# Thought steps: small row block held still in four column groups, weights moved past it

### What is the reference?

```python
def _L1_ffn_ref(x, ...):
    EPS = 1e-06
    K_STEPS = 4
    x_norm = layer_norm(x, in_gamma, in_beta)
    thought = x_norm[:, -1, :] @ agg_w + agg_b
    for _ in range(K_STEPS):
        t = layer_norm(thought, pn_gamma, pn_beta)
        t = jax.nn.gelu(t @ d1_w + d1_b, approximate=False)   # 256 x 1024
        thought = thought + (t @ d2_w + d2_b)                 # 1024 x 256
    broadcast = (thought @ bc_w + bc_b)[:, None, :]
    gate = jax.nn.sigmoid(x @ gate_w + gate_b)
    out = x + gate * broadcast
    return layer_norm(out, out_gamma, out_beta)

x = x + _L1_ffn_ref(_layernorm(x, axis=-1), ...)
```

### What does the change do?

The four rows, padded to 32 columns, become the stationary operand of `d1_w`'s products, four times side by side in TensorE's columns (`tile_position=(0, g * 32)`), and the weights move past them: 8 products of 256 columns for d1, and 8 for d2, each set in four column groups. `hidden` then is 128 x 256 (group by column) and needs two transposes and a copy before d2; d2's four partial sums are copied and added by one more product with a 0/1 matrix. `pn_gamma` and `pn_beta` move from two VectorE passes into the ScalarE copy behind the transpose, `d2_b` is added to `thought` ahead of the products. The chain's first rows are now loaded from `x` at the stage's start and normalized twice, before `Norm` writes its tiles and before TensorE transposes them; the loads are ordered to match. The bias `d1_b` is laid out for the new shape by one transpose and two products.

```diff
+        if between:
+            between()
...
             @block.sync
             def _(sp):
-                for name, to in weights.items():
-                    sp.dma_start(to[:], dram[name].rearrange("(c p) n -> p c n", p=P)).then_inc(loaded, 16)
...
-                sp.wait_ge(norm.xn_done, TT)
-                sp.dma_start(last_x[:], m.x_n[P - 1:P, 1:TT:2, :]).then_inc(last_loaded, 16)
+                sp.dma_start(last_x[:], m.x[P - 1:P, 1:TT:2, :]).then_inc(last_loaded, 16)
...
+                for n, name in enumerate(small_names):
+                    sp.dma_start(small[:, n, :], dram[name].partition_broadcast(B)).then_inc(first_loaded, 16)
+                load("agg_w", first_loaded)
+                sp.dma_start(pick[:], dram["pick"]).then_inc(first_loaded, 16)
+                sp.dma_start(d1_columns[:], dram["d1_b"]).then_inc(first_loaded, 16)
+                load("d1_w", loaded)
+                for n, name in enumerate(("pn_gamma", "pn_beta")):
+                    for c in range(DC):
+                        sp.dma_start(pn[:, n, c:c + 1], dram[name].rearrange("(c p u) -> c p u", p=P, u=1)[c]).then_inc(loaded, 16)
+                load("d2_w", loaded)
+                load("gate_w", loaded)
+                load("bc_w", loaded)
...
-                norm.tensor(pe)
-                norm.ready(pe)
-                pe.wait_ge(loaded, 16 * n_loads)
...
+                pe.wait_ge(first_loaded, 16 * n_first)
                 turn(0)
                 project(weights["agg_w"])
+                pe.transpose(active_bank[0:chunks, 0:P], d1_columns[:], m.ident[:]).then_inc(bias_turned, 1)
+                norm.tensor(pe)
+                pe.wait_ge(bias_turned, 2)
+                pe.wait_ge(cleared, 2)
+                for i in range(span // P):
+                    last = pe.matmul(parts_bank[:, i * P:(i + 1) * P], to_group[:, i, :, :].rearrange("c g r -> c (g r)"), d1_rows[:],
+                                     start=True, stop=True)
+                last.then_inc(bias_spread, 1)
+                norm.ready(pe)
+                pe.wait_ge(loaded, 16 * n_loads)
                 for n in range(STEPS1):
                     turn(1 + n)
-                    for j in range(chunks):
-                        for c in range(DC):
-                            last = pe.matmul(hidden_bank[:, j * B:(j + 1) * B], weights["d1_w"][:, c, j * P:(j + 1) * P],
-                                             rows_t[:, c, :], start=(c == 0), stop=(c == DC - 1))
+                    for c in range(DC):
+                        for g in range(groups):
+                            last = pe.matmul(hidden_bank[g * ROWS:(g + 1) * ROWS, 0:span], rows_t[:, c, :],
+                                             weights["d1_w"][:, c, g * span:(g + 1) * span], start=(c == 0), stop=(c == DC - 1),
+                                             tile_position=(0, g * ROWS))
                     last.then_inc(hidden_ready, 1)
                     pe.wait_ge(active_done, n + 1)
+                    for i in range(span // P):
+                        last = pe.transpose(active_bank[:, i * P:(i + 1) * P], active[:, i * P:(i + 1) * P], m.ident[:])
+                    last.then_inc(active_turned, 1)
+                    pe.wait_ge(active_kept, n + 1)
+                    for i in range(span // P):
+                        for g in range(groups):
+                            last = pe.matmul(parts_bank[g * ROWS:(g + 1) * ROWS, 0:D], active_t[:, i, g * ROWS:(g + 1) * ROWS],
+                                             weights["d2_w"][:, g * span // P + i, :], start=(i == 0), stop=(i == span // P - 1),
+                                             tile_position=(0, g * ROWS))
+                    last.then_inc(parts_ready, 1)
+                    pe.wait_ge(parts_kept, n + 1)
                     pe.wait_ge(product_read, n + 1)
-                    for j in range(chunks):
-                        last = pe.matmul(row_bank[0:B, 0:D], active[:, j, :], weights["d2_w"][:, j, :],
-                                         start=(j == 0), stop=(j == chunks - 1))
-                    last.then_inc(product_ready, 1)
+                    pe.matmul(row_bank[0:B, 0:D], sum_of[:], parts[:], start=True, stop=True).then_inc(product_ready, 1)
                     gate_products(step_tiles(n))
...
+                act.wait_ge(bias_spread, 1)
+                act.copy(d1_b[:], parts_bank[:, 0:span]).then_inc(bias_spread, 1)
+                act.wait_ge(loaded, 16 * n_loads)
                 for n in range(STEPS1):
-                    keep_turn(1 + n)
+                    act.wait_ge(turned, n + 2)
+                    for c in range(DC):
+                        last = act.activation(rows_t[:, c, 0:B], turn_bank[:, c * B:(c + 1) * B], ACT.Identity, bias=pn[:, 1, c:c + 1],
+                                              scale=pn[:, 0, c:c + 1])
+                    last.then_inc(turn_kept, 1)
                     act.wait_ge(hidden_set, n + 1)
                     act.activation(active[:], hidden[:], ACT.Gelu).then_inc(active_done, 1)
+                    act.wait_ge(active_turned, n + 1)
+                    act.copy(active_t[:], active_bank[:, 0:span].rearrange("p (i q) -> p i q", i=span // P)).then_inc(active_kept, 1)
+                    act.wait_ge(parts_ready, n + 1)
+                    act.copy(parts[:], parts_bank[:, 0:D]).then_inc(parts_kept, 1)
...
-                    link(dve.tensor_scalar(rows[:], of[:], moments[:, 0:1], rstd[:], ALU.subtract, ALU.mult))
-                    link(dve.tensor_tensor(rows[:], rows[:], small[:, gamma, :], ALU.mult))
-                    dve.tensor_tensor(rows[:], rows[:], small[:, beta, :], ALU.add).then_inc(rows_set, 1)
+                    return dve.tensor_scalar(rows[:], of[:], moments[:, 0:1], rstd[:], ALU.subtract, ALU.mult)
+
+                def first_rows():
+                    link(dve.tensor_reduce(sum_of[:], m.ident[:].rearrange("p (g r) -> p r g", r=ROWS)[:, 0:B, :], AX_X, ALU.add))
+                    dve.wait_ge(last_loaded, 16)
+                    link(norm_rows(0, last_x, Norm.EPS))
+                    dve.wait_ge(first_loaded, 16 * n_first)
+                    link(norm_rows(1, rows, eps))
+                    link(dve.tensor_tensor(rows[:], rows[:], small[:, IN_GAMMA, :], ALU.mult))
+                    dve.tensor_tensor(rows[:], rows[:], small[:, IN_BETA, :], ALU.add).then_inc(rows_set, 1)
+
+                norm.vector(dve, between=first_rows)
...
                 for n in range(STEPS1):
-                    norm_rows(1 + n, thought, PN_GAMMA, PN_BETA)
+                    norm_rows(2 + n, thought, eps).then_inc(rows_set, 1)
+                    link(dve.tensor_tensor(ahead[:], thought[:], small[:, D2_B, :], ALU.add))
                     if n:
                         gate_sums(step_tiles(n - 1))
                     dve.wait_ge(hidden_ready, n + 1)
+                    dve.tensor_tensor(hidden[:], hidden_bank[:, 0:span], d1_b[:], ALU.add).then_inc(hidden_set, 1)
                     dve.wait_ge(product_ready, n + 2)
-                    dve.tensor_tensor(delta[:], row_bank[0:B, 0:D], small[:, D2_B, :], ALU.add).then_inc(product_read, 1)
+                    dve.tensor_tensor(thought[:], row_bank[0:B, 0:D], ahead[:], ALU.add).then_inc(product_read, 1)
                     dve.wait_ge(product_read, n + 2)
-                    link(dve.tensor_tensor(thought[:], thought[:], delta[:], ALU.add))
```

More of the change, by code:

```diff
@@ L151, in tile, with vector @@
         return self.banks[t % 2][:, 0:D].rearrange("p (c q) -> p c q", c=DC)
-    def vector(self, dve):
+    def vector(self, dve, between=None):
         m = self.m
@@ L1478, in thought_stage @@
     B = BATCH
-    IN_GAMMA, IN_BETA, AGG_B, PN_GAMMA, PN_BETA, D2_B, BC_B = range(7)
-    small_names = ("in_gamma", "in_beta", "agg_b", "pn_gamma", "pn_beta", "d2_b", "bc_b")
+    ROWS = 32
+    groups = P // ROWS
+    span = HIDDEN1 // groups
+    IN_GAMMA, IN_BETA, AGG_B, D2_B, BC_B = range(5)
+    small_names = ("in_gamma", "in_beta", "agg_b", "d2_b", "bc_b")
     GATE_B, OUT_GAMMA, OUT_BETA = range(3)
@@ L1486, in thought_stage @@
                    "gate_w": st.sbuf("gate_w", [P, DC, D])}
-        d1_b = st.sbuf("d1_b", [P, chunks])
+        d1_columns = st.sbuf("d1_columns", [P, chunks])
+        d1_rows = st.sbuf("d1_rows", [chunks, P])
+        to_group = st.sbuf("to_group", [chunks, span // P, groups, ROWS])
+        d1_b = st.sbuf("d1_b", [P, span])
+        pn = st.sbuf("pn", [P, 2, DC])
         small = st.sbuf("small", [B, len(small_names), D])
@@ L1492, in thought_stage @@
         thought = st.sbuf("thought", [B, D])
+        ahead = st.sbuf("ahead", [B, D])
         stats = st.sbuf("stats", [B, 6])
@@ L1497, in thought_stage @@
         rows = st.sbuf("rows", [B, D])
[L1498 to L1501, removed]
+        rows_t = st.sbuf("rows_t", [P, DC, ROWS])
+        sum_of = st.sbuf("sum_of", [P, B])
+        hidden = st.sbuf("hidden", [P, span])
```

(82 more changed lines are left out.)

### Where does the old version spend its time?

How to read it: one execution, slowest core, us unless ns; L and a number is a source line. 1 busy time by engine, 2 the same in 40 slices (tenths; PEclk the granted TensorE clock), 3 DMA queues, 4 the chain that set the end, 5 groups by cost and what they waited for, 6 DMA issues and landing times. The chain is left out here.

```text
span 2401.0 us, 43052 instructions
## 1 busy us (share of the span) xinstructions
PE 2100.3 (87%) x12466; PEld 1744.0 (73%) x12466; DVE 1583.6 (66%) x4455; ACT 1217.1 (51%) x3017; POOL 778.6 (32%) x1123
## 2 busy tenths in 40 slices
PE   5799978598999997859999988888858999996999
PEld 3555556476889995538999977777647999995887
DVE  6687848784777876267777876211147778885665
ACT  4788842274666664026666641332215666662333
POOL 4433312110333331022333217777732332211221
PEclk9777789889999998669999988999988999997999
DMA  2157020101221111000000013878850000004431
GB/s 62 42 112 190 0 88 1 54 12 44 73 72 50 70 66 56 1 24 21 20 17 16 13 44 116 253 242 243 245 173 29 16 17 20 20 1 114 118 107 51
DMA packets 135297, 175.06 MB, mean 73 GB/s; under 512 B 44212, under 2 KB 101540, under 8 KB 132488
## 3 DMA queue, kind: packets, MB, share of 16 engines
q1 hardware_dynamic: 124104, 141.33, 20.1%
q0 software_dynamic: 10656, 29.11, 3.9%
q10 hardware_dynamic: 416, 3.15, 0.3%
HBM read 156.62 MB, written 36.83 MB: 81 GB/s over the span
## 5 line engine op out<-in xcount | busy, mean ns | idle before, releaser
L2311 DVE COPY l2f_x_t<-bank 128x256 f32<-128x256 f32 x111 | 47.1, 425 | 219.0 <-PE bank L2046 219.0
L634 ACT ACTIVATE l1a_prob<-l1a_masked,l1a_shift,l1a_q_scale 128x512 f32<-128x512 f32 x128 | 104.4, 816 | 79.8 <-DVE l1a_shift L688 78.8
L634 ACT ACTIVATE l2a_prob<-l2a_masked,l2a_shift 128x512 f32<-128x512 f32 x128 | 92.7, 725 | 79.8 <-DVE l2a_shift L692 77.1
L634 ACT ACTIVATE l3a_prob<-l3a_masked,l3a_shift 128x512 f32<-128x512 f32 x128 | 92.8, 725 | 79.4 <-DVE l3a_shift L692 76.7
L1173 ACT ACTIVATE l0a_prob<-bank,l0a_shift 128x496 f32<-128x496 f32 (+1 forms) x256 | 122.6, 552 | 2.4 <-DVE l0a_shift L1197 2.3
L2189 POOL DMA_INDIRECT l2f_y_rows<-l2f_y,l2f_target x111 | 110.3, 994 | 33.8 <-issue 25.6
L2184 POOL DMA_INDIRECT l2f_x_rows_of<-l2f_x_rows,l2f_table x111 | 108.7, 979 | 37.2 <-issue 23.2
L2058 PE MATMUL bank<-l2f_x_t,l2f_w 128*128 128x128 f32 x888 | 120.0, 279 | 0.0
L2147 ACT COPY l2f_y<-bank 128x256 f32<-128x256 f32 x111 | 41.3, 372 | 150.5 <-DMA l2f_y_rows<-l2f_y,l2f_target 131.4
L1192 DVE TENSOR_REDUCE l0a_top<-bank 128x1 f32<-128x496 f32 (+1 forms) x256 | 90.3, 412 | 34.5 <-PE bank L1131 34.3
L2058 PEld LDWEIGHTS bank<-l2f_x_t,l2f_w 128*128 128x128 f32 x888 | 110.9, 196 | 0.1
(11 more groups left out here) (563 smaller groups left out, 7566.0 us busy)
## 6 DMA issues: line engine op xcount, KB each, us to landing
l2f_w<-w_rows SPq DMA_DIRECT2D x111, 304.0 KB
l1a_side<-rms SPq DMA_DIRECT2D x16, 1024.0 KB, 4.8
w_rows<-in_l2f_w SPq DMA_DIRECT2D x4, 2048.0 KB
l2f_in_block<-l2f_y_rows SPq DMA_DIRECT2D x8, 768.0 KB, 6.4
l3f_raw<-in_l3f_w SPq DMA_DIRECT2D x24, 256.0 KB, 3.8
l3f_mix<-shares SPq DMA_DIRECT2D x16, 384.0 KB, 3.5
l2f_w_rest<-in_l2f_w SPq DMA_DIRECT2D x111, 48.0 KB
w_rows<-in_l2f_w SPq DMA_DIRECT2D x8, 512.0 KB
```

The lines of the kernel that those rows point to most:

```text
L634: act.activation(prob[:, unit, :], masked[:, unit, :], ACT.Exp, bias=shift[:, unit:unit + 1], scale=q_scale[:, slot, t:t + 1] if qk_norm e ...
L2311: dve.tensor_copy(x_t[:, b % 2, :], turn_bank[b % 2][:, 0:D]).then_inc(x_kept, 1)
```

### How long did it take before?

| | |
|---|---|
| time, median of 3 runs | 2403.39 us (2403.37 to 2404.02) |
| the profiled execution's own time | 2402.78 us |
| its span | 2401.0 us |
| busy: PE / PE weight loads / DVE / ACT / POOL | 87% / 73% / 66% / 51% / 32% |
| first load of the thought stage issued | 938.92 us |
| transfers of 3.3 MB in the stage | landing from about 940 to 949.5 us, at up to 423 GB/s |
| last rows fetched: issued, first use by DVE | 947.76, 952.82 us |
| `thought` of the first product complete; first, second step's product read | 958.6; 976.14 us, and 16.5 to 17 us from then on |
| last step's product read | 1024.78 us |
| granted TensorE clock, 953 to 957.6; 957.6 to 977; 977 to 994; 994 to 1010; 1010 to 1027 us | 0.50; 0.54; 0.80; 0.68; 0.70 |
| DVE add, 128 x 256 / 4 x 256 float32 | 0.40 / 0.41 us |
| ACT on 128 x 256 float32 (copy, Sigmoid), mean | 0.37 to 0.40 us |
| ACT table load for Gelu, once | 1.28 us |

### What did the forecast say?

The prediction took the steps as a latency-bound serial chain. Minus 20.5 us over four steps and minus 5.5 us at the start made minus 26 us: 2377 us, range 2368 to 2387.

### Did it help?

The kernel now needs 1.3% less time.

The changed kernel takes 2371.63 us (median of 4 runs: 2371.47, 2371.57, 2371.69 and once 2376.1) against 2403.7 us of the kernel before beside it: a ratio of 0.9872, 95% interval 0.986 to 0.9884. The profiled execution took 2371.69 us, its span is 2369.9 us against 2401.0 us.

The account below looks back on a forecast made before the run.

Parts of the forecast that it names:

- its 1.9 us a set: TensorE, each step's d1 or d2 set: eight products in overlapping column groups should take about 1.9 us.
- The step: Each of four serial steps: from 16.7 us to 11.6 us, minus 5.1 each, 20.5 us in all.
- 16.7 less 5, 4.3 and 1.3 us: A 16.7 us step: d1 products lose about 5, d2 products 4.3, VectorE's gamma, beta and delta passes 1.3 us.
- 3.3 us of additions: Added per step: wider ScalarE work and bias add 0.6, transposes and copy 1.2, partial-sum copy 0.45, summing product 1.05 us.
- a clock that might stay at 0.50: TensorE with less work: gate products take 3.5 us, not 1.99, delaying the next transpose by about 1 us.
- The start: Stage start: rows no longer wait for tiles; first d1 products near 956.6 instead of 962.07 us, minus 5.5 us.
- transfers end near 950 to 951 us and not bind: Loads at the stage's start: they end near 950 to 951 us and do not delay the first d1 products.
- The tile transposes: TensorE at the stage's start: 4.75 us of transposes behind the agg product, ending near 955.5 us.
- Groups one after another: TensorE's sets: no overlap, 6.5 to 7 us each, step about 20.5 us, 2412 us in all; slower overall 0.03.
- table between Identity and Gelu: ScalarE in the steps: table swaps at 1.28 us a load take back up to 10 us, still faster; no separate chance.

### Why was the prediction right, and where its sizes were off?

Measured were 2371.6 us, minus 32 us, against a forecast of 2377 us (2368 to 2387), minus 26 us. The way, and the reason given for it, were right. Two terms had the wrong size, the steps' too small and the start's too large, and the errors partly hid each other.

- **The main cause: products in four column groups overlap, and each step's two sets of products shrink.** In the profile before, the d1 products took 5.3 to 7.0 us and the d2 products 5.1 to 6.5 us of a step of 15.1 to 16.8 us; after, either set takes 1.07 us at the upper clock and 1.94 us at the lower. With these products alone put back, the kernel took 2397.2 us, 25.6 us more by the medians, and in the profiled executions the four steps took 23.2 us more. With the d2 products alone set into one column group, same shapes and number, their set took 3.64 us where the d1 set beside it took 1.07 us, and the kernel 2383.0 us. The forecast took the overlap from layer 0's attention, where 32 such records took 3.63 us, and its 1.9 us a set was met at 1.94 us, at the lower clock there too (granted 0.52 and 0.50). The Trainium skill (TensorEngine Tiling (Array Packing), Theoretical Speedup) gives up to 4 times for a small dimension of 32 or less; here 3.64 / 1.07 = 3.4 times.

- **The step was mis-sized: 11.6 us forecast, 9.14 us measured.** The terms that the forecast lists were right: 16.7 less 5, 4.3 and 1.3 us, plus 3.3 us of additions, is 9.4 us. It went on with "10.5 to 11 us", for which it lists no term, and raised that to 11.6 us for a clock that might stay at 0.50, with longer gate products. On the mean of four steps the d1 set lost 5.0 us and the d2 set 4.2 us; what left VectorE was worth 1.1 us, net of the longer ScalarE pass, by the run with the products put back; and the additions, as what is left of the difference, come to 3.3 us. The clock stayed at 0.50 for the first step alone: the three intervals between readings took 8.92, 8.47 and 10.02 us at granted clocks of 0.89, 1.00 and 0.75, where the kernel before had 0.77, 0.69 and 0.69. So the four steps, from the first d1 products to the last reading, lost 27.7 us (62.7 to 35.0) and not 20.5. Steps wholly at 0.50, in two variants that leave the steps' work as it is, took 12.2 and 12.3 us, so that 11.6 us was near for the clock it assumed. With extra products in TensorE's waits three steps ran at 1.00 and took 8.48 us each.

- **The start was over-sized: minus 5.5 us forecast, minus 2.8 measured.** The forecast had the transfers end near 950 to 951 us and not bind, and the first d1 products at 956.6 us; they started at 958.67 us. First, the transfers landed at 955.6 us, and VectorE, done with the agg product's result at 951.1 us, waited 4.46 us for them. The small loads were put first, so the large ones are issued later (first d1 weights at 942.47 instead of 939.36 us, the first load of the stage at 938.31 instead of 938.92). That this made the transfers late, by some 3.7 us, is read off these rows; no run tried the order of loads alone, and leaving out four loads of 4 bytes a partition moved the last landing by 0.87 us, less than the 1.1 us by which variants with all loads differ. Second, the forecast had no time for what stands behind the bias products on TensorE. The tile transposes ended at 955.5 us, as forecast, but the bias products ended at 956.64 us, and the transposes of the rows with their ScalarE pass took another 1.09 us. By these rows, and as an estimate, the first d1 products could not have started before about 957.7 us even with the transfers in time: the wait for them cost about 0.9 us of the 2.1 us, the missing term the rest. With the rows' chain put back behind the tiles, but the rows loaded early from x, the first step began 0.07 us later, still behind the last transfer. So starting the chain with the four rows alone brought next to nothing. What is left of the gain is 2.45 us ahead of the first step's statistics, where the rows are no longer fetched by a DMA behind the tiles, for which VectorE had sat idle 7.2 us, and 0.34 us between these and the d1 products, where the two passes are gone and a longer ScalarE pass has come.

- **Behind the steps, not foreseen:** plus 1.9 us behind the last step, where the gate products took 3.78 us at the lower clock instead of 1.99, and minus 1.9 us in the next stage's start, where the granted clock was 1.00 instead of 0.86 and 0.72. They happened to cancel.

- **The rivals.** Groups one after another would have given 6.5 to 7 us a set; the trace shows 1.07 to 1.94. ScalarE loaded no table between Identity and Gelu: in the steps one load stands, 1.28 us, behind the first Identity pair and beside the first d1 products.

- **The sum:** -0.6 ahead of the stage, -2.8, -27.7, +1.9, -1.9: -31.1 us of the span, where the forecast had -5.5 and -20.5. That the total came within 6 us is in part luck: the steps gave 7.2 us more than forecast and the start 2.7 us less.

### What carries over to other kernels?

Where few rows meet large weights in a serial chain, hold the rows still in several column groups and move the weights past them: even with two transposes, two copies and a summing product added, a step of 15.1 to 16.8 us became 8.5 to 10 us. Add up the listed terms once more before an allowance goes on top: here they gave 9.4 us and the step took 9.14. Price such a step at both levels of the clock, since the same step ran at either here (8.5 and 12.2 us). Before work is moved ahead in a stage's start, look at which transfer lands last and what stands behind it on each engine: if the next step needs that transfer, the move brings nothing. Ordering the loads by use, with a wait for each, would be the next thing to try; no run here did.

### What did the runs show of the hardware?

- Products of different column groups overlap whatever their order in the program: with both products of a group next to each other a set took 1.09 and 1.96 us, against 1.07 and 1.94 us alternating. In both kernels the set's 16 records start in four rounds of four, 0.22 us from round to round at full clock; all in one column group they start one by one, 0.22 us apart, and take 3.64 us. The Trainium skill (TensorE: Matmul & The Clock Gate, Part 3, The mechanism) says that matmuls start strictly in program order. By that, the neighbours in one group would have held up the other groups, for some 2.8 to 3 us a set by the estimate made ahead of the run, and the traces do not show it. Whether the chip or the compiler put the products in another order isn't shown; the starts within a round lie about 7 ns apart in the alternating order and about 15 ns in the other.
- One program of this length has more than one time: the changed kernel took 2371.47 to 2371.69 us three times and 2376.1 us once. No trace was taken of the last. In traces of variants, a step of the same operations took 8.47 us at a granted clock of 1.00, 10.02 us at 0.75 and 12.2 us at 0.50, so one step's clock can make 3.7 us of difference.
- With extra products that nothing reads the stage was 6.3 us shorter (75.05 against 81.36 us), 5.6 us of it in stretches of a higher granted clock; the kernel as a whole took 2370.3 us, 1.3 us less. It is one trace of each.
- The same stage began between 938.3 and 940.8 us in kernels whose code ahead of it is the same. What moves it was not tried. Its last transfer landed 16.6 to 17.7 us behind its first load with the same loads in the same order. Both spreads are as large as some of the effects sought here.
